# Up-projection's second K block as 64x64 quarters, with the first bias in the Gelu

**Profiler page.** The page is one execution under the profiler, slowest core; times in us unless marked ns, Lnnn a source line. Parts: engine busy times, 40 slices in busy tenths (PEclk is TensorE's granted clock), DMA queues, the critical chain, the costliest instruction groups (busy, mean ns, idle before and its releaser), DMA issues.

```text
span 511.0 us, 18558 instructions
## 1 busy us (share of the span) xinstructions
PE 483.7 (95%) x7664; PEld 415.7 (81%) x7664; DVE 290.5 (57%) x758; ACT 169.4 (33%) x288; POOL 186.5 (36%) x306
## 2 busy tenths in 40 slices
PE   6999999999998999999999999997979999999995
PEld 5547899999987999999477667664869999999994
DVE  5463467676467656535434656653476556565644
ACT  2313143434020334335530443333103343434420
POOL 4523167675223455422700000111115355555420
PEclk9999999999999999999999999998998999999999
DMA  8999921212393111103154799910101111111116
GB/s 246 252 265 259 306 80 49 64 51 58 108 342 119 35 42 42 42 19 113 44 173 114 202 259 251 238 54 1 63 31 34 35 41 38 47 36 44 32 33 185
DMA packets 48005, 56.82 MB, mean 111 GB/s; under 512 B 5292, under 2 KB 39726, under 8 KB 47921
## 3 DMA queue, kind: packets, MB, share of 16 engines
q1 hardware_dynamic: 41700, 44.54, 32.3%
q0 software_dynamic: 4992, 10.23, 7.3%
q10 hardware_dynamic: 1232, 0.89, 0.7%
HBM read 42.66 MB, written 12.98 MB: 109 GB/s over the span
## 4 chain that ended last, share of the span: by engine, by line
PE 82%; DVE 8%; DMA 6%; issue 2%; SPq 1%; ACT 1%; POOL 0%; ACTq 0%; DVEq 0%; POOLq 0%
PE bank L857 25%; PE bank L872 16%; PE bank L1059 4%; PE bank L1082 4%; PE bank L774 3%; PE bank L916 3%; PE bank L918 3%; PE bank L1097 3%; PE bank L989 2%; PE bank L833 2%; PE bank L836 2%; PE bank L952 2%; DMA gather<-y_rows 2%; PE bank L1120 2%; DMA x<-in_x 1%
## 5 line engine op out<-in xcount | busy, mean ns | idle before, releaser
L857 PE MATMUL bank<-xt,arena 128*64 128x64 f32 (+1 forms) x3712 | 122.4, 221 | 1.1 <-DVE xt L1344 1.1
L857 PEld LDWEIGHTS bank<-xt,arena 128*64 128x64 f32 (+1 forms) x3712 | 120.8, 137 | 3.1 <-DVE xt L1344 1.5
L556 POOL DMA_INDIRECT y_rows<-gather,store_row x52 | 58.4, 1123 | 85.1 <-DVE gather L1365 80.4
L661 ACT ACTIVATE hidt<-bank 128x384 f32<-128x384 f32 (+1 forms) x104 | 46.7, 449 | 128.8 <-PE bank L857 124.7
L544 POOL DMA_INDIRECT gather<-x_rows,fetch_row x52 | 55.7, 1071 | 46.8 <-POOL fetch_row L541 31.1
L874 PE MATMUL bank<-arena,hidt 128*64 128x192 f32 x384 | 72.4, 327 | 0.0
L872 PE MATMUL bank<-w,hidt 128*64 x384 | 72.4, 326 | 0.0
L1339 DVE COPY arena<-w 128x768 f32 (+1 forms) x128 | 63.7, 557 | 13.8 <-issue 9.6
L774 PE MATMUL bank<-ident 128*128 128x128 f32 x528 | 67.2, 287 | 4.0 <-POOL token_at L514 4.0
L774 PEld LDWEIGHTS bank<-ident 128*128 128x128 f32 x528 | 63.9, 200 | 4.8 <-POOL token_at L514 4.0
L1365 DVE TENSOR_TENSOR gather<-bank,w_bias 64x192 f32<-64x192 f32 x64 | 22.7, 355 | 58.9 <-PE bank L874 58.5
(11 more groups left out here) (187 smaller groups left out, 792.5 us busy)
## 6 DMA issues: line engine op xcount, KB each, us to landing
w<-in_w_b SPq DMA_DIRECT2D x8, 576.0 KB
w<-in_w_d SPq DMA_DIRECT2D x8, 576.0 KB
x_rows<-xn SPq DMA_DIRECT2D x20, 192.0 KB, 3.4
arena<-in_fc SPq DMA_DIRECT2D x8, 384.0 KB
w<-in_w_b SPq DMA_DIRECT2D x8, 384.0 KB
w<-in_w_d SPq DMA_DIRECT2D x8, 384.0 KB
xn<-y_rows SPq DMA_DIRECT2D x12, 192.0 KB, 3.4
q_rows<-w SPq DMA_DIRECT2D x3, 768.0 KB, 4.3
```

Source lines behind the costliest of these rows:

```text
L556: pool.indirect_dma_start(out=y_rows, out_offset=bass.IndirectOffsetOnAxis(store_row[u][:, :], 0), in_=y[u], in_offset=None).then_inc(stor ...
L661: act.activation(hidt[u][:, n * per:(n + 1) * per, :], h_ps[u][n][:, 0:per * P].rearrange("p (k t) -> p k t", t=P), ACT.Gelu).then_inc(s.h ...
L857: last = pe.matmul(h_ps[u][n][g * SEG:(g + 1) * SEG, k * P + half * SEG:k * P + (half + 1) * SEG], s.tile_w[u][half][0:rows, c, f:f + SEG] ...
```

**Starting point.**

| | before |
|---|---|
| median time | 513.07 us |
| profiled execution: time, span | 512.57 us, 511.0 us |
| granted TensorE clock, mean | 0.993 |
| busy: TensorE, its weight loads | 95%, 81% |
| busy: VectorE, ScalarE, GpSimd | 57%, 33%, 36% |
| share of the chain that ended last: up (L857) | 25% |
| share of that chain: down, first segment (L872) | 16% |

**Task.**

```python
def moe(x, Wg, bg, W1, b1, W2, b2):          # layer D; A and B differ in width and choice
    gates = softmax(x @ Wg + bg)
    topk_g, topk_i = top_k(gates, K)         # K = 2 (A, D) or 1 (B)
    h = gelu(einsum('nd,edf->enf', x, W1) + b1[:, None, :])    # d = 192; f = 512 (A) or 768 (B, D)
    y = einsum('enf,efd->end', h, W2) + b2[:, None, :]
    return x + einsum('ne,end->nd', combine, y)
```

**Patch.** The bias row leaves the matmul. The second K block, now 64 rows, is kept folded: rows 64 to 127 of the second weight buffer hold the other half of the output columns, and the turned rows of channels 128 to 191 are produced on both partition halves. The second block's products are then 64x64 quarters, two in rows and two in columns. All of a tile's up-projection is one call, first K block first, then the second. Its result is signalled once. The Gelu adds the bias from a 128x1 pointer per 128 outputs and segment, so it is split from two instructions a tile into 8 (A) or 12 (B, D). VectorE copies half as many elements for the second block, and a small bias copy more for each segment. TensorE's step becomes up of the next tile, turn of the tile after next, down of this one.

```diff
-        words_a = 2 * E * FA + E * (FA // P) * C + 4 * FA + (FA // P) * C + E * C + C
+        words_a = 3 * E * FA // 2 + E * (FA // P) * C + 4 * FA + (FA // P) * C + E * C + C
...
+            def load_rest(s, up, e):
+
+                for n in range(2):
+                    sp.dma_start(s.w_in[1][n * REST:(n + 1) * REST, e, :],
+                                 a[up][e][P:C, n * s.width // 2:(n + 1) * s.width // 2]).then_inc(s.weights, 16)
...
             def gelu_tile(s, j, u):
+                per = s.chunks // 2
+                act.wait_ge(s.h_ps, j + 1)
+                act.wait_ge(s.first_bias, j + 1)
                 for n in range(2):
-                    act.wait_ge(s.h_ps, 2 * j + n + 1)
-                    per = s.chunks // 2
-                    act.activation(hidt[u][:, n * per:(n + 1) * per, :],
-                                   h_ps[u][n][:, 0:per * P].rearrange("p (k t) -> p k t", t=P), ACT.Gelu).then_inc(s.hidt, 1)
+                    for k in range(per):
+                        for half in range(2):
+                            own = slice(half * SEG, (half + 1) * SEG)
+                            last = act.activation(hidt[u][:, n * per + k, own], h_ps[u][n][:, k * P + half * SEG:k * P + (half + 1) * SEG],
+                                                  ACT.Gelu, bias=tile_bias[u][:, half, n * per + k:n * per + k + 1])
+                    last.then_inc(s.hidt, 1)
...
-                pe.matmul(dst[SEG:P, 1, :], ones_col[:, :], ident[:, :], start=True, stop=True)
+                pe.matmul(dst[SEG:P, 1, :], src[:, P:C], ident[:, :], start=True, stop=True)
...
-            def up(s, j, u, n, first):
+            def up(s, j, u):
+
+                pe.wait_ge(s.tile_xt, j + 1)
+                if j >= 2:
+                    pe.wait_ge(s.hidt, 2 * j - 2)
                 per = s.chunks // 2
+                for n in range(2):
+                    for k in range(per):
+                        for half in range(2):
+                            for g in range(2):
+                                f, own = (n * per + k) * P + g * SEG, slice(half * SEG, (half + 1) * SEG)
+                                pe.matmul(h_ps[u][n][g * SEG:(g + 1) * SEG, k * P + half * SEG:k * P + (half + 1) * SEG],
+                                          s.tile_w[u][half][0][:, f:f + SEG], xt[u][:, 0, own],
+                                          start=(k == 0 and half == 0), stop=False, skip_group_check=True)
                 for k in range(per):
                     for half in range(2):
-                        own = slice(half * SEG, (half + 1) * SEG)
-                        for c, rows in ((0, P), (1, REST + 1)):
-                            for g in range(2):
-                                f = (n * per + k) * P + g * SEG
+                        for g in range(2):
+                            for n in range(2):
+                                rows, f, own = slice(n * REST, (n + 1) * REST), k * P + g * SEG, slice(half * SEG, (half + 1) * SEG)
                                 last = pe.matmul(h_ps[u][n][g * SEG:(g + 1) * SEG, k * P + half * SEG:k * P + (half + 1) * SEG],
-                                                 s.tile_w[u][half][0:rows, c, f:f + SEG], xt[u][0:rows, c, own],
-                                                 start=(c == 0), stop=(c == 1))
+                                                 s.tile_w[u][half][1][rows, f:f + SEG], xt[u][rows, 1, own],
+                                                 start=False, stop=(k == per - 1 and half == 1), skip_group_check=True)
                 last.then_inc(s.h_ps, 1)
...
                 def step(j, u, first, left):
 
+                    if left >= 1:
+                        up(s, j + 1, 1 - u)
+                    if left >= 2:
+                        tile_xt(s, j + 2, u, False)
                     for n in range(2):
-                        if left >= 1:
-                            up(s, j + 1, 1 - u, n, first)
                         down(s, j, u, n)
-                        if n == 0 and left >= 2:
-                            tile_xt(s, j + 2, u, False)
...
-                    for c, rows in ((0, P), (1, REST + 1)):
-                        dve.tensor_copy(s.tile_w[u][half][0:rows, c, :],
-                                        s.w_in[0:rows, c, ds(e, 1), :].rearrange("p o f -> p (o f)"))
+                    for c in range(2):
+                        dve.tensor_copy(s.tile_w[u][half][c], s.w_in[c][:, ds(e, 1), :].rearrange("p o f -> p (o f)"))
+
+            def take_bias(s, j, u):
+
+                for half in range(2):
+                    e = dve.snap(tile_expert[u][half], min_val=0, max_val=E - 1)
+                    last = dve.tensor_copy(tile_bias[u][:, half, 0:s.chunks], s.w_in_bias[:, ds(e, 1), :].rearrange("p o k -> p (o k)"))
+                last.then_inc(s.first_bias, 1)
```

More of the change, by code:

```diff
@@ L81, in build @@
         seg_at = sb("seg_at", [P, SEGS])
-        ones_col = sb("ones_col", [P, SEG])
         tile_at = sb("tile_at", [P, TILES_A])
@@ L125, in build @@
         xt = [sb(f"xt{u}", [P, 2, P]) for u in range(2)]
+        gate_xt = [sb(f"gate_xt{u}", [CH + 1, 2, P]) for u in range(2)]
+        tile_bias = [sb(f"tile_bias{u}", [P, 2, FB // P]) for u in range(2)]
+        fc1_bias, w1_bias = sb("fc1_bias", [P, E, FA // P]), sb("w1_bias", [P, E, FB // P])
         y = [gather2[:, DEPTH + u, :] for u in range(DEPTH)]
@@ L152, in carve, with carve_first @@
             return ap.rearrange(f"p ({' '.join(names)}) -> p {' '.join(names)}", **dict(zip(names, dims)))
-        tile_w_a = [[carve(tile_words, P, 2, FA) for _ in range(2)]]
+        def carve_first(words, f):
+            return carve(words, P, f), carve(words, P, f // 2)
+        tile_w_a = [[carve_first(tile_words, FA) for _ in range(2)]]
         hidt = [carve(hidt_words, P, FB // P, P) for _ in range(2)]
@@ L166, in build @@
         taken.clear()
-        fc1 = carve(arena, P, 2, E, FA)
+        fc1 = carve(arena, P, E, FA), carve(arena, P, E, FA // 2)
         fc2 = carve(arena, P, E, FA // P, C)
         sw1, sw3 = carve(arena, CH + 1, 2, FA), carve(arena, CH + 1, 2, FA)
-        tile_w_a.append([arena[:, at:at + 2 * FA].rearrange("p (c f) -> p c f", c=2)
+        tile_w_a.append([(arena[:, at:at + FA], arena[:, at + FA:at + 3 * FA // 2])
                          for at in (taken[arena.tensor.name] - 4 * FA, taken[arena.tensor.name] - 2 * FA)])
@@ L176, in build @@
         sw2_bias = carve(arena, P, C)
-        w1, w2 = carve(w1_words, P, 2, E, FB), carve(w2_words, P, E, FB // P, C)
+        w1, w2 = (carve(w1_words, P, E, FB), carve(w1_words, P, E, FB // 2)), carve(w2_words, P, E, FB // P, C)
         taken.clear()
@@ L207, in build @@
         taken[arena.tensor.name] = tile_w_from
-        tile_w_bd = [[carve(arena, P, 2, FB) for _ in range(2)] for _ in range(2)]
+        tile_w_bd = [[carve_first(arena, FB) for _ in range(2)] for _ in range(2)]
         tile_out_bd = [carve(arena, P, FB // P, C) for _ in range(2)]
@@ L233, in build, with __init__ @@
         class Stage(Norm):
-            def __init__(self, name, eps, choices, tiles, width, w_in, w_out, bias, tile_w, tile_out, gate_w, gate_rows):
+            def __init__(self, name, eps, choices, tiles, width, w_in, w_in_bias, w_out, bias, tile_w, tile_out, gate_w, gate_rows):
                 super().__init__(name, eps)
@@ L238, in __init__ @@
                 self.chunks = width // P
-                self.w_in, self.w_out, self.bias = w_in, w_out, bias
+                self.w_in, self.w_in_bias, self.w_out, self.bias = w_in, w_in_bias, w_out, bias
                 self.tile_w, self.tile_out = tile_w, tile_out
@@ L251, in __init__ @@
                 self.tile_xt_ps, self.tile_xt = sem(f"{name}_tile_xt_ps"), sem(f"{name}_tile_xt")
+                self.first_bias = sem(f"{name}_first_bias")
                 self.h_ps, self.hidt = sem(f"{name}_h_ps"), sem(f"{name}_hidt")
@@ L257, in build @@
         stored = [sem(f"stored{u}") for u in range(DEPTH)]
-        A = Stage("A", 1e-6, 2, TILES_A, FA, fc1, fc2, fc2_bias, tile_w_a, tile_out_a, gate[0], CH)
-        B = Stage("B", 1e-5, 1, TILES_B, FB, w1, w2, w2_bias, tile_w_bd, tile_out_bd, gate[1], CH + 1)
-        D = Stage("D", 1e-5, 2, TILES_D, FB, w1, w2, w2_bias, tile_w_bd, tile_out_bd, gate[2], CH + 1)
+        A = Stage("A", 1e-6, 2, TILES_A, FA, fc1, fc1_bias, fc2, fc2_bias, tile_w_a, tile_out_a, gate[0], CH)
+        B = Stage("B", 1e-5, 1, TILES_B, FB, w1, w1_bias, w2, w2_bias, tile_w_bd, tile_out_bd, gate[1], CH + 1)
+        D = Stage("D", 1e-5, 2, TILES_D, FB, w1, w1_bias, w2, w2_bias, tile_w_bd, tile_out_bd, gate[2], CH + 1)
         Cn = Norm("C", 1e-6)
@@ L284, in build @@
         dve_step, pool_step = sem("dve_step"), sem("pool_step")
-        N_CONSTS = 13
-        WEIGHT_LOADS = 2 + 3 * E
+        N_CONSTS = 12
+        WEIGHT_LOADS = 2 + 4 * E
         ATTN_PREP = 4
@@ L326, in front_xt @@
         def front_xt(s, t):
```

(51 more changed lines are left out.)

**After the run.** The kernel now needs 2.7% less time.

The changed kernel took 499.53 us (median of four launches, 496.85 to 500.18), against 512.74 us for the kernel before (four launches). The ratio on record is 0.9732, with a 95% interval of 0.9693 to 0.9771: 13.2 us faster by the medians.

The account below looks back on a forecast made before the run. TensorE was taken to bound the tile loops of B and D, with GpSimd also full in A; 513.1 - 15.7 (B and D) - 1 (A) = 496 us, range 489 to 509.

Parts of the forecast that it names:

- its largest term: Tile loops of B and D: 0.49 us saved a tile, 15.7 us over their 32 tiles.
- What bounds the loops of B and D: Tile loops of B and D: TensorE bounds them; one up-projection half holds it 1.39 us for 48 records.
- What a foursome costs: Second K block, four records together: 75 ns each, 12 replacing 24 pairs of 58 ns, 0.49 us saved a tile.
- Every tile saves alike, 32 times: Loops of B and D: 0.49 us saved on each of 32 tiles, 15.7 us in all.
- Records started no faster than every 29 ns, the rival way to a slower kernel: TensorE's foursomes cost 116 ns, saving nothing, and ScalarE's handovers show: 516 us; slower by over 0.2%: 0.11.
- Stage A gives about 1 us: Stage A's 20 tiles: GpSimd full at 3.53 us and no shorter, so about 1 us, not 20 x 0.33.
- ScalarE stays below TensorE: ScalarE, B and D: 12 activations of 0.15 to 0.25 us plus 1.16 us copy, under a 4.7 us period.
- The new place of the turn: TensorE's reordered step: leaves a whole turn and down product to hide ScalarE's work; no term in the sum.

**Why the forecast held, and where its steps missed.**

The forecast was 496 us, with a range of 489 to 509; 499.53 us was measured. The saving was 13.2 us and not the 16.7 of its sum: its largest term was too large, and two small ones were too small. The main cause of the gain is the one forecast: in stages B and D TensorE is the limit, and the second K block of the up-projection takes half the slots (a slot is the 58.3 ns in which a group of records starts together), since two row halves of the array now work at once. With the same products issued so that the row halves hardly ever meet, and nothing else different from the changed kernel, the time was 520.68 us instead of 499.5 (on a chip where the kernel before took 512.39), and a tile of D took 5.31 us instead of 4.79.

- **What bounds the loops of B and D: right.** TensorE has a tile every 5.19 us before and every 4.79 us after, and in these two stages the trace after shows it waiting for another engine only in the first tiles.
- **What a foursome costs: this term was mis-sized.** The forecast put 75 ns on each, as an estimate between 58 and 116, and so a saving of 0.49 us a tile. In fact four quarters take the 58.3 ns of a pair, 0.70 us saved, and each passage from the products of 128 rows to quarters and back costs 0.31 us, a term that the forecast didn't have. Net 0.39 us (5.187 - 4.793), so 32 x 0.39 = 12.6 us and not 15.7. With the quarters issued in three stretches a tile in B and D and two in A, instead of one, the kernel took 525.3 us, and a tile of D 0.307 us more for each further round trip. The Trainium skill has this in "TensorEngine Tiling (Array Packing)", Key Properties: a change of the tiling mode drains TensorE. The trace agrees in that time is lost there: 158 and 107 ns at the entry and 169 and 160 ns at the exit, where 58, 58, 58 and 109 are usual.
- **Every tile saves alike, 32 times: not so at the start of a stage.** From first up-projection to last down, B and D together gained 10.4 us, not 12.6. Most of the difference is in the first tiles. The second tile's up-projection now comes right behind its own turn, so TensorE waits for the turned rows twice in each stage, 1.1 us in all, where before it waited once, 0.5 us; and in B a gather came 0.5 us late in this execution. Waits of TensorE in stage D of the changed kernel, from 383 to 474 us:

```profile
PE bank L871 <- DVE xt L1371: 1.1, 2, 0.5
```

  So the forecast's 15.7 us of B and D became 10.4, its 1 us of A became 1.6, and 0.6 us more came from outside the loops: 12.6 us of span in place of 16.7.
- **Records started no faster than every 29 ns, the rival way to a slower kernel: it didn't happen.** Four records start 6 to 7 ns apart and the next four 58 ns after the first, 14.6 ns a record. The Trainium skill, "TensorE: Matmul & The Clock Gate", section "Wait — 56ns, not 53.3ns?", gives about 25 ns as the least distance between starts. The measurement decides here: neighbours in different parts of the array start at about a quarter of that. The same page's Part 3, The mechanism, has about 4 ns between such neighbours, which is nearer.
- **Stage A gives about 1 us: the size was right and the reason wrong.** The forecast had GpSimd full at 3.53 us a tile, its round no shorter after the change, and so next to no gain. A became shorter by 1.2 us from first to last turn (67.7 to 66.5) and by 1.6 us as a whole loop. Before the change GpSimd was indeed full, with gathers that took up to 1.33 us and followed each other at 3.5 to 3.8 us, while TensorE went at 3.603 us on tiles fetched ahead. But its round did get shorter: the gathers of the changed kernel's A take 0.99 us each (why is open). And with GpSimd's row copies taken out, so that it idled over 1.1 us a tile, A stayed at 66.4 us. TensorE's own need fell from 3.603 to 3.443 us only, 8 slots saved being 0.47 us and the passage costing 0.31 us, and VectorE's chain then held the stage near 3.54 us. It runs from the end of a down-projection over the output bias, the input bias and the weights to the turned rows, 3.52 us in the rows below (0.33 + 106.46 - 103.27). Timeline of VectorE and a line of the waits of stage A in the changed kernel (total us, times, longest):

```profile
103.27 0.72 DVE L1392 TENSOR_TENSOR gather<-bank,arena 64x192 f32<-64x192 f32 x2 [0.33 <-PE bank L896]
104.03 0.31 DVE L1366 COPY tile_bias<-fc_bias 128x4 f32 x2
104.64 1.39 DVE L1360 COPY tile_w<-arena 128x512 f32 x4 [0.30 <-issue]
106.04 0.42 DVE L1371 COPY xt<-bank 128x256 f32<-128x256 f32 x1
```

```profile
PEld bank L871 <- DVE xt L1371: 4.9, 17, 0.8
```

  The copy of the turned rows (L1371) comes last, at 106.46, and the weight loads of the next up-projection waited for it 17 times, 4.9 us in all. With the input-bias copies moved behind it TensorE came to 3.443 us a tile, until GpSimd's 3.475 us held it, and with GpSimd's row copies taken out as well every tile had 3.443 us.
- **ScalarE stays below TensorE: right.** Twelve Gelus of 64 columns with a bias pointer take 2.56 us, one every 0.20 us (the starts are 196 ns apart), in the forecast's 0.15 to 0.25 us. With the 1.16 us copy that is 3.7 us of a 4.79 us tile.
- **The new place of the turn gives nothing by itself: it had been counted at nothing.** Put back between the two halves of the down-projection, with all else of the change, the kernel took 500.49 us.

**What to carry to other kernels.**

Halving a matmul's contraction so that four quarters run in the array at once doubles the rate even for products of 64 columns, but count the passages between heights: each round trip costs as much as five slots here (0.31 us against 58 ns), so gather all low products of a step in one stretch. With few low products to a passage the gain is lost: 4.79 us became 5.41 with three stretches, more than the 5.19 of the kernel without quarters. A block that is one row over the half (65 with its bias row) forgoes this, and moving that row into an activation's bias was cheap, as ScalarE had time. When the leading engine gets faster, list the rounds of all others at the new period: in A three engines lay within 0.1 us (3.44, 3.475 and 3.54), and the one that looked full was not the one that held.

**What the runs showed of the hardware.**

- Four float32 quarters (64x64, 64 columns) start 6 to 7 ns apart, and such a slot takes the same 58.3 ns as a slot of two 128x64 products.
- The gap at the change of height is there even when the low products run only in pairs (158 and 107 ns with the row halves kept apart), and its last part falls on the second slot of whatever follows: 160 ns for 109 in a turn, 213 for 163 in a down-projection.
- Where the issue order passes from one row half to the other, neighbouring pairs fall together by themselves: three times in the 24 pairs of a tile of D.
- A launch of the changed kernel at a granted clock of 1.000 took 496.85 us, those at 0.992 and 0.993 took 498.89 to 500.18 us. In the profiled one the clock fell for a while from the higher to the lower of its two levels (2.4 and 1.2 GHz), in the thin part of TensorE's work ahead of D and again at the end. Windows of that kernel (columns: stretch, length, busy time and instructions by engine, granted clock, DMA share, GB/s):

```profile
336.00:346.00 10.00, 8.45 (x80) 5.48 (x73) 5.46 (x14) 3.76 (x8) 1.94 (x4) 1.00 0.01 2
345.00:352.00 7.00, 4.90 (x32) 2.44 (x30) 1.29 (x5) 2.55 (x5) 1.12 (x2) 0.76 0.00 0
487.00:498.40 11.40, 5.88 (x25) 5.53 (x24) 3.16 (x7) 0.00 (x0) 0.00 (x0) 0.85 0.56 178
```

  The mean clock is 0.76 over the 7 us from 345 us, where TensorE was busy 4.90 of 7.00 us, and 0.85 in the last stretch. The launch at 1.000 was 2.0 to 3.3 us below the other three, so a difference between kernels of 2 us has to be read from periods, not from whole times.
